# Two gated cross-attention layers on eight cores: scores before the first key projection, and new orders on all engines

## The chip, the cores and the metric

The kernel runs on 8 cores of one Trainium2 chip. Each core takes 4 of the 32 batches, with its own copy of all weights to load, and the cores do not exchange anything. The time is the device time in microseconds of the slowest core.

## The reference

x is 32 batches of 128 tokens with 256 features, and so is the context. Four residual steps follow each other; each normalises x over its features first:

```python
x = x + tanh(g_xattn[0]) * attention0(layernorm(x), ctx, ctx)      # 8 heads of 32, no projections
x = x + tanh(g_ffn[0])   * relu_ffn(layernorm(x))                  # 256 -> 64, 64 x 16 hidden, 64 -> 256
x = x + tanh(g_xattn[1]) * attention1(layernorm(x), ctx)           # 16 heads of 64; w_q, w_kv, w_out
x = x + tanh(g_ffn[1])   * experts(layernorm(x))                   # 32 routed (8 chosen) + 2 shared
```

attention0 is softmax(q k^T / sqrt(32)) v with q from the normalised x, and k and v the context itself. attention1 normalises again with gamma and beta, projects q, k and v, and projects the result with w_out. The expert step computes silu(h w_gate) * (h w_up), weights it per token and expert, and multiplies by w_down.

## The kernel before

All data of a core is on chip at once; the four batches are b = 0 to 3, and pairs of them p = 0, 1. Precise products are made in three passes (`three_passes`, L66 to L70): both factors are split into a high part (ScalarE, `w.high`, L256, `context_high`, L272) and a low part (GpSimd, `w.low`, L262, `context_low`, L276).

There is no loop over stages. Each engine has one list of steps written out by hand, and semaphores alone tie them together; an engine runs its list strictly in order. Only from the fifth expert on does a loop take over.

Steps that the text speaks of:
- **Loads**, all from SyncE (SP) in one list: pieces `x0` (x of batch 0 with small constants), `ctxT0` (the identity for transposes and the transposed context of batch 0), `b1` (context and x of batch 1), `x23`, `ctxT23`; the key weights in quarters (L239), the value weights in halves (L244), the context itself in pairs (L119), further constants (L124), then output weights `w.load(3)` and query weights `w.load(2)` (L236), then the experts (L1103).
- **First attention**: per batch `norm0.moments` and `apply` on VectorE (L181, L183, L201), the reciprocal deviation between them on GpSimd (L192, L195); `a0.transposed` on TensorE (L445), `queries` (copy, VectorE, L503), `mask_keys` (the context laid out per head, ScalarE L556 for batches 0 and 1, GpSimd L578 for 2 and 3), `scores` in two steps per batch (L462), `maxima` (L508), `exponentials` (L568), `transposed_probs` (L478), `copy_probs` (L541), `values` (L488), `copy_output` (L517), `turned_back` (L496), `output` and `residual` (L530, L548).
- **Projections** `proj.fill(i)`, i = 0 to 25, share two banks by turns; each is copied out by ScalarE for even i and by VectorE for odd i (`proj.copy`, L379, L381, L383). 0 to 3 are the keys of pair 0 from unsplit weights (L335), 4 to 7 values of pair 0, 8 to 11 keys of pair 1, then values, transposes of the normalised x (14 and 21, L324) and queries. `fill(i)` waits until the copy of i-2 is made.
- **Feed-forward**: `ffn.transposed`, `first_product`, eight times `hidden` (ScalarE, L660) and `second_sums` (VectorE, L671, L674), `last_product`.
- **Second attention**: eight steps u (a batch and half its heads): `scores` (L738), `maxima` (L801), `exponentials` (L839), `normalised` (L807, L809), `transposed_probs` (L753), copies (L815, L846), `values` (L772), `high_output` and `low_output` (L854, L820), `projected`.

A few small products of ones (`warm_up`, L132) keep TensorE busy until the first data is in.

Of the kernel before, what the change touches and what calls it, by code (L numbers as in the profile page):

```python
# [1255 lines left out]
def build(nc, a):  # L1256
    with ExitStack() as ctx:
# [3 lines left out]
        k = Shared(nc, a, sem, sb, ps)  # L1261
# [37 lines left out]
        router_bank = k.bank[4]  # L1299
# [31 lines left out]
        def _(pool):  # L1331
# [3 lines left out]
            w.low(pool, 0, 0)  # L1335
            norm0.inverse_deviation(pool, 2)
            norm0.inverse_deviation(pool, 3)
            a0.mask_keys_pool(pool, 2)
            w.context_low(pool, 0)
            w.low(pool, 1, 0)  # L1340
            w.low(pool, 1, 1)
            w.low(pool, 1, 2)
            a0.mask_keys_pool(pool, 3)
# [5 lines left out]
            k.gate_biases(pool)  # L1349
            w.low(pool, 0, 1)  # L1350
            norm1.inverse_deviation(pool, 0)
            w.low(pool, 0, 2)
            w.low(pool, 0, 3)
            w.low(pool, 0, 4)
            w.low(pool, 0, 5)
            norm1.inverse_deviation(pool, 1)
            w.low(pool, 0, 6)
            w.low(pool, 0, 7)
            ffn.hidden_biases(pool)
            w.low(pool, 3, 0)  # L1360
            w.context_low(pool, 1)
            w.low(pool, 3, 1)
            ffn.add_bias(pool, 0)
            norm1.inverse_deviation(pool, 2)
            ffn.add_bias(pool, 1)
            w.low(pool, 2, 0)
            ffn.add_bias(pool, 2)
            w.low(pool, 3, 2)
# [4 lines left out]
            w.low(pool, 2, 4)  # L1373
            w.low(pool, 2, 5)
            w.low(pool, 2, 6)
            w.low(pool, 3, 3)
            norm2.inverse_deviation(pool, 0)
            w.low(pool, 3, 4)
            w.low(pool, 3, 5)
            w.low(pool, 2, 7)  # L1380
            a1.add_bias(pool, 0)
            w.low(pool, 3, 6)
            ffn.add_bias(pool, 3)
            w.low(pool, 3, 7)
            norm2.inverse_deviation(pool, 1)
            ex.weights_low_third(pool, 0, 0)
            ex.weights_low_third(pool, 0, 1)
            a1.add_bias(pool, 1)
            ex.weights_low_third(pool, 0, 2)
            a1.add_bias(pool, 2)  # L1390
            norm3.inverse_deviation(pool, 0)
            router.low(pool, 0)
            ex.weights_low_third(pool, 1, 0)
            ex.weights_low_third(pool, 1, 1)
            norm3.inverse_deviation(pool, 1)
            a1.add_bias(pool, 3)
            ex.weights_low_third(pool, 1, 2)
            ex.weights_low_third(pool, 2, 0)
            norm3.inverse_deviation(pool, 2)
            ex.weights_low_third(pool, 2, 1)  # L1400
            router.low(pool, 1)
            ex.weights_low_third(pool, 2, 2)
            norm3.inverse_deviation(pool, 3)
            ex.weights_low_third(pool, 3, 0)
            router.low(pool, 2)
            ex.hidden_low(pool, 0)
# [4 lines left out]
            ex.weights_low_third(pool, 4, 2)  # L1411
            ex.hidden_low(pool, 1)
            ex.hidden_low(pool, 2)
            ex.weights_low(pool, 5)
# [11 lines left out]
        def _(dve):  # L1426
            k.set_ones(dve)
            norm0.moments(dve, 0)
            norm0.apply(dve, 0)
            norm0.moments(dve, 1)  # L1430
# [10 lines left out]
            a0.queries(dve, 3)  # L1441
            a0.inverse_sums(dve, 0)
            a0.maxima(dve, 1, 0)
            a0.copy_probs(dve, False, 0, 0)
            proj.copy(dve, False, 1)
# [4 lines left out]
            a0.inverse_sums(dve, 1)  # L1450
# [464 lines left out]
```

## Time and profile before

| | before |
|---|---|
| median of 3 runs | 257.65 us (257.16 to 275.62) |
| the profiled execution | 257.11 us; span of its slowest core 255.2 us |
| spans of the eight cores | 252.8 to 255.2 us |
| TensorE busy | 243.4 us, 95% of the span |
| VectorE, ScalarE, GpSimd busy | 179.7, 146.9, 123.4 us |
| moved from memory | 19.83 MB read, 0.52 MB written |

The span goes from the first to the last instruction of a core. Busy time is the union of an engine's instructions. PE is the tensor engine, DVE VectorE, ACT ScalarE, POOL GpSimd, SP SyncE, which only issues transfers here. Lines (L462) are lines of the kernel.

### The profile page before, as it was taken

To read this page: it belongs to the slowest core of one execution; us is meant where nothing else is said; L and a number is where in the kernel's file an instruction comes from. 1 tells how busy PE (TensorE), PEld (TensorE's weight loads), DVE (VectorE), ACT (ScalarE), POOL (GpSimd) and SP (SyncE) were. 2 spreads that over 40 slices of the span, in tenths; PEclk is the share of its full clock that TensorE was granted. 3 is DMA by queue.
4 is the path that set the end of the run, shared out by engine and by line. 5 is a ranking of instruction groups with operands and counts; after the bars stand their busy time and mean duration, and the time that the engine had idled before them with its cause. 6 is when DMAs were issued, how large, how long until landed. Compare 5 with 4: busy or idle time off the path is not lost.

```text
span 255.2 us, 4865 instructions; the slowest of 8 cores (252.8 to 255.2 us)
## 1 busy us (share of the span) xinstructions
PE 243.4 (95%) x1696; PEld 210.1 (82%) x1696; DVE 179.7 (70%) x385; ACT 146.9 (58%) x391; POOL 123.4 (48%) x140
## 2 busy tenths in 40 slices
PE   8599999899899999999999999999999999999994
PEld 6367769679797888998888888988898888888893
DVE  1495769875779998459784767677676868676776
ACT  3489898673899997262474535353535445353422
POOL 1479688781031131736789653534445353535202
PEclk9999999999999999999999999999999999999999
DMA  5971331000502000220334334242323333230002
GB/s 133 294 256 22 146 123 46 0 3 0 186 3 64 0 4 1 64 62 17 109 90 150 88 106 121 68 123 68 121 68 117 92 95 118 68 124 2 0 3 82
DMA packets 7799, 20.66 MB, mean 81 GB/s; under 512 B 864, under 2 KB 1632, under 8 KB 7520
## 3 DMA queue, kind: packets, MB, share of 16 engines
q1 hardware_dynamic: 7488, 20.09, 25.4%
q8 instruction: 14, 0.23, 0.3%
q10 hardware_dynamic: 288, 0.26, 0.3%
q14 instruction: 9, 0.07, 0.1%
HBM read 19.83 MB, written 0.52 MB: 80 GB/s over the span
## 4 chain that ended last, share of the span: by engine, by line
PE 85%; DVE 7%; DMA 3%; issue 1%; ACT 1%; DVEq 0%; SPq 0%; ACTq 0%
PE banks L68 23%; PE banks L70 22%; PE banks L69 22%; DMA attn_w_raw<-in_attn_keys 3%; PE banks L753 3%; PE banks L772 3%; PE banks L738 3%; PE banks L335 2%; PE banks L462 2%; PE banks L478 1%; DVE x_normed L201 1%; PE banks L488 1%; DVE f_g L674 1%; DVE block L1198 1%; PE banks L895 1%
## 5 line engine op out<-in xcount | busy, mean ns | idle before, releaser
L1157 POOL TENSOR_TENSOR w_low<-w_raw,w_high 128x768 fp32r<-128x768 f32 x29 | 53.7, 1853 | 52.0 <-ACT w_high L1120 52.0
L1135 ACT ACTIVATE gu_high<-gu 128x512 fp32r<-128x512 f32 (+1 forms) x35 | 21.5, 618 | 68.9 <-PE banks L70 63.3
L1198 DVE SCALAR_TENSOR_TENSOR block<-banks,combine,block 128x256 f32<-128x256 f32 x130 | 54.0, 478 | 1.7 <-PE banks L70 1.7
L70 PE MATMUL banks<-hT_low,w_high 128*128 128x512 f32 (+1 forms) x144 | 54.9, 381 | 0.0
L69 PE MATMUL banks<-hT_high,w_low 128*128 128x512 f32 (+1 forms) x144 | 54.7, 380 | 0.0
L68 PE MATMUL banks<-hT_high,w_high 128*128 128x512 f32 (+1 forms) x144 | 54.4, 378 | 0.1
L1167 DVE TENSOR_TENSOR gu<-silu,banks 128x512 f32<-128x512 f32 x34 | 23.4, 687 | 37.1 <-ACT silu L1127 37.0
L68 PE MATMUL banks<-w_high,gu_high 128*128 128x256 f32 x136 | 38.1, 280 | 0.5 <-DVE block L1198 0.5
L69 PE MATMUL banks<-w_high,gu_low 128*128 128x256 f32 x136 | 37.8, 278 | 0.0
L70 PE MATMUL banks<-w_low,gu_high 128*128 128x256 f32 x136 | 37.8, 278 | 0.0
L70 PEld LDWEIGHTS banks<-hT_low,w_high 128*128 128x128 f32 x144 | 27.1, 188 | 4.8
L68 PEld LDWEIGHTS banks<-hT_high,w_high 128*128 128x128 f32 x144 | 27.0, 188 | 4.4 <-DVE gu L1167 0.2
L69 PEld LDWEIGHTS banks<-hT_high,w_low 128*128 128x128 f32 x144 | 27.0, 188 | 4.2
L1120 ACT ACTIVATE w_high<-w_raw 128x768 fp32r<-128x768 f32 x34 | 28.5, 839 | 2.7 <-PE banks L70 2.7
L262 POOL TENSOR_TENSOR attn_w_low<-attn_w_raw,attn_w_high 128x256 fp32r<-128x256 f32 x32 | 23.2, 748 | 8.1 <-ACT attn_w_high L256 8.0
L68 PEld LDWEIGHTS banks<-w_high,gu_high 128*128 128x128 f32 x136 | 25.5, 188 | 2.0 <-DVE gu_low L1177 0.7
L69 PEld LDWEIGHTS banks<-w_high,gu_low 128*128 128x128 f32 x136 | 25.7, 189 | 1.3
L70 PEld LDWEIGHTS banks<-w_low,gu_high 128*128 128x128 f32 x136 | 25.6, 188 | 0.0
L839 ACT ACTIVATE probs<-banks,a_minus_max 128x128 f32<-128x128 f32 x64 | 22.8, 402 | 1.0 <-DVE a_minus_max L801 0.7
L1127 ACT ACTIVATE silu<-banks 128x512 f32<-128x512 f32 x34 | 20.3, 596 | 1.6 <-PE banks L70 1.6
L1177 DVE TENSOR_TENSOR gu_low<-gu,gu_high 128x512 fp32r<-128x512 f32 (+1 forms) x27 | 17.8, 663 | 0.0
L1151 POOL TENSOR_TENSOR w_low<-w_raw,w_high 128x256 fp32r<-128x256 f32 x15 | 10.8, 738 | 13.8 <-ACT w_high L1120 13.8
(154 smaller groups left out, 476.9 us busy)
## 6 DMA issues: line engine op xcount, KB each, us to landing
w_raw<-in_experts SPq DMA_DIRECT2D x34, 384.0 KB, 3.1
attn_w_raw<-in_attn_w SPq DMA_DIRECT2D x2, 1024.0 KB, 5.0
attn_w_raw<-in_attn_keys SPq DMA_DIRECT2D x4, 256.0 KB, 9.0
attn_w_raw<-in_attn_values SPq DMA_DIRECT2D x2, 512.0 KB, 10.3
constants_b<-in_pack_b SPq DMA_DIRECT2D x1, 607.0 KB, 11.3
ctx<-in_ctx SPq DMA_DIRECT2D x2, 256.0 KB, 9.4
block<-in_piece_b SPq DMA_DIRECT2D x1, 256.0 KB, 3.4
block<-in_piece_x SPq DMA_DIRECT2D x1, 256.0 KB, 8.1
```

The lines of the kernel that those rows point to most:

```text
L68: pe.matmul(out, ah, bh, start=first, stop=False)
L69: pe.matmul(out, al, bh, start=False, stop=False)
L70: return pe.matmul(out, ah, bl, start=False, stop=last)
L262: pool.tensor_tensor(self.l[c][:, at], self.raw[:, c % 2, at], self.h[c][:, at].bitcast(F32), ALU.subtract)\
L839: ins = act.activation(self.pr[:, par, hh, :], self.k.bank[2 * par + e][:, m * P:m * P + P], ACT.Exp, bias=self.nmax[:, par, e * 4 + m:e * ...
L1120: act.activation(self.wh[:, r, :], self.raw[:, e % RAW, :], ACT.Copy).then_inc(self.high_done, 1)
L1127: act.activation(self.silu[:, e % 2], self.BG[e % 2][:], ACT.Silu).then_inc(s["silu_done"], 1)
L1135: act.activation(self.gh[:, e % 2, t], self.gu[:, e % 2, t], ACT.Copy).then_inc(s["hi_done"], 1)
L1157: pool.tensor_tensor(self.wl[:, r, :], self.raw[:, e % RAW, :], self.wh[:, r, :].bitcast(F32), ALU.subtract)\
L1167: dve.tensor_tensor(self.gu[:, e % 2], self.silu[:, e % 2], self.BU[e % 2][:], ALU.mult)\
L1177: eng.tensor_tensor(self.gl[:, e % 2, t], self.gu[:, e % 2, t], self.gh[:, e % 2, t].bitcast(F32), ALU.subtract).then_inc(s["lo_done"], 1)
L1198: dve.scalar_tensor_tensor(xb, self.outputs(e, b), self.router.comb[:, b, e:e + 1], xb, ALU.mult, ALU.add)\
```

## The change

No operation of the computation is added or dropped; one more product of ones is run at the start. What changes is the order of the lists. The lists of SyncE and of TensorE's start:

```diff
         def _(sp):
-            k.load_piece(sp, 'b1')
             k.load_piece(sp, 'x0')
             k.load_piece(sp, 'ctxT0')
+            k.load_piece(sp, 'b1')
+            k.load_piece(sp, 'x23')
             w.load_keys(sp, 0)
-            k.load_piece(sp, 'x23')
             w.load_keys(sp, 1)
+            w.load_half(sp, 1, 0)
             k.load_piece(sp, 'ctxT23')
+            w.load_keys(sp, 2)
             k.load_context(sp, 0)
-            w.load_half(sp, 1, 0)
-            w.load_keys(sp, 2)
-            k.load_context(sp, 1)
             w.load_half(sp, 1, 1)
             w.load_keys(sp, 3)
             k.load_more_constants(sp)
             w.load(sp, 3)
+            k.load_context(sp, 1)
             w.load(sp, 2)
+            ex.load(sp, 0)
             ex.load(sp, 2)
             ex.load(sp, 1)
-            ex.load(sp, 0)
             ex.load(sp, 3)
...
         def _(pe):
             k.warm_up(pe, 7)
             a0.transposed(pe, 0)
+            k.warm_up(pe, 2)
+            a0.transposed(pe, 1)
             k.warm_up(pe, 1)
+            a0.scores(pe, 0, 0)
+            a0.scores(pe, 0, 1)
             proj.fill(pe, 0)
-            a0.scores(pe, 0, 0)
-            a0.transposed(pe, 1)
-            a0.scores(pe, 0, 1)
-            proj.fill(pe, 1)
             a0.transposed(pe, 2)
             a0.transposed(pe, 3)
             a0.scores(pe, 1, 0)
+            proj.fill(pe, 1)
             a0.transposed_probs(pe, 0, 0)
```

VectorE and ScalarE at the start:

```diff
             norm0.moments(dve, 0)
+            norm0.moments(dve, 1)
             norm0.apply(dve, 0)
-            norm0.moments(dve, 1)
             a0.queries(dve, 0)
             norm0.apply(dve, 1)
             norm0.moments(dve, 2)
             norm0.moments(dve, 3)
+            norm0.apply(dve, 2)
             a0.maxima(dve, 0, 0)
+            a0.queries(dve, 1)
+            norm0.apply(dve, 3)
             a0.maxima(dve, 0, 1)
-            norm0.apply(dve, 2)
-            norm0.apply(dve, 3)
-            a0.queries(dve, 1)
             a0.queries(dve, 2)
+            a0.maxima(dve, 1, 0)
             a0.queries(dve, 3)
...
         def _(act):
+            a0.mask_keys(act, 0)
+            a0.mask_keys(act, 1)
             w.context_high(act, 0)
-            a0.mask_keys(act, 0)
             w.high(act, 0, 0)
-            a0.mask_keys(act, 1)
+            a0.exponentials(act, 0, 0)
             proj.copy(act, True, 0)
+            w.high(act, 1, 0)
+            a0.exponentials(act, 0, 1)
             w.high(act, 0, 1)
```

Further on, the places that the prediction speaks of (TensorE at the end of the first attention, VectorE around the second norm, TensorE in the second attention, ScalarE at the first experts):

```diff
             proj.fill(pe, 6)
+            ffn.transposed(pe, 0)
             a0.values(pe, 2)
-            ffn.transposed(pe, 0)
+            ffn.first_product(pe, 0)
             a0.turned_back(pe, 2)
-            ffn.first_product(pe, 0)
+            proj.fill(pe, 7)
             a0.transposed_probs(pe, 3, 0)
             a0.transposed_probs(pe, 3, 1)
-            proj.fill(pe, 7)
+            proj.fill(pe, 8)
             a0.values(pe, 3)
-            proj.fill(pe, 8)
             a0.turned_back(pe, 3)
...
             ffn.residual(dve, 2)
+            ffn.residual(dve, 3)
             norm2.moments(dve, 2)
-            ffn.residual(dve, 3)
             norm2.moments(dve, 3)
-            proj.copy(dve, False, 19)
             norm2.apply(dve, 2)
             norm2.apply(dve, 3)
+            proj.copy(dve, False, 19)
             a1.maxima(dve, 0)
...
             proj.fill(pe, 25)
+            a1.scores(pe, 3)
             a1.transposed_probs(pe, 1)
-            a1.scores(pe, 3)
             a1.values(pe, 0)
             a1.scores(pe, 4)
+            a1.transposed_probs(pe, 2)
             a1.values(pe, 1)
-            a1.transposed_probs(pe, 2)
...
             ex.silus(act, 1)
             ex.hidden_high(act, 0)
+            ex.weights_high(act, 5)
             ex.hidden_high(act, 1)
             ex.silus(act, 2)
-            ex.weights_high(act, 5)
```

In the second attention the scores of steps 6 and 7 also move one or two places back, and values, transposes and projections change places in pairs. On ScalarE the conversions of weights (`w.high`, `ex.weights_high`), copies and exponentials change places in the same manner all through the first three layers. On GpSimd the masks come as batch 3 and then 2, behind the first two low parts; `ffn.add_bias`, `ffn.hidden_biases` and both norms of pair 0 of the feed-forward come ahead of the last three low parts of the key weights; and the low parts of output and query weights alternate in another way.

## Rows read from the trace of the kernel before

**Rows 1.** The page: busy us, share of the span and instructions of each engine.
```profile
PE 243.4 (95%) x1696; PEld 210.1 (82%) x1696; DVE 179.7 (70%) x385; ACT 146.9 (58%) x391; POOL 123.4 (48%) x140
```
**Rows 2.** Windows: stretch, length, busy PE, PEld, DVE, ACT, POOL, clock, DMA share, GB/s.
```profile
6.30:20.00 13.70, 10.55 (x59) 7.23 (x62) 8.52 (x20) 8.81 (x33) 8.11 (x13) 1.00 0.80 257
20.00:60.00 40.00, 38.03 (x281) 30.04 (x281) 30.16 (x70) 31.68 (x92) 30.55 (x50) 1.00 0.15 54
60.00:82.00 22.00, 20.21 (x217) 18.48 (x216) 16.28 (x24) 18.45 (x79) 4.37 (x7) 1.00 0.22 73
82.00:250.00 168.00, 167.84 (x1123) 148.99 (x1122) 121.07 (x264) 85.03 (x186) 77.89 (x61) 1.00 0.24 71
250.00:256.00 6.00, 1.65 (x12) 1.48 (x12) 2.72 (x7) 0.81 (x2) 1.43 (x2) 0.84 0.26 87
```
**Rows 3.** Spans and granted clocks of two more cores.
```profile
core 2: 254.3 us, clock 1.000
...
core 4: 253.4 us, clock 1.000
```
**Rows 4.** Timeline, slowest core, TensorE: start, us, operation, count, idle before and releaser.
```profile
6.75 0.41 PE L445 MATMUL banks<-block,x_normed 128*128 128x128 f32 x2 [0.45 <-DVE x_normed L201]
...
10.14 1.96 PE L335 MATMUL banks<-block,attn_w_raw 128*128 128x256 f32 x8 [2.55 <-DMA attn_w_raw<-in_attn_keys]
...
12.04 0.70 PE L462 MATMUL banks<-qT,a_qT 64*128 64x256 f32 x4
...
13.67 1.99 PE L335 MATMUL banks<-block,attn_w_raw 128*128 128x256 f32 x8
...
18.07 1.89 PE L335 MATMUL banks<-block,attn_w_raw 128*128 128x256 f32 x8
```
**Rows 5.** Loads, us to landing: slowest core's third to fifth, then cores 4's, 2's third.
```profile
block<-in_piece_ctxT SPq DMA_DIRECT2D x1, 192.0 KB, 3.3
...
attn_w_raw<-in_attn_keys SPq DMA_DIRECT2D x1, 256.0 KB, 7.9
...
block<-in_piece_x SPq DMA_DIRECT2D x1, 256.0 KB, 8.1
...
block<-in_piece_ctxT SPq DMA_DIRECT2D x1, 192.0 KB, 5.3
...
block<-in_piece_ctxT SPq DMA_DIRECT2D x1, 192.0 KB, 5.0
```
**Rows 6.** Timelines of TensorE: core 4's first and third key product, core 2's third.
```profile
7.97 1.97 PE L335 MATMUL banks<-block,attn_w_raw 128*128 128x256 f32 x8
...
16.25 1.89 PE L335 MATMUL banks<-block,attn_w_raw 128*128 128x256 f32 x8
...
16.07 1.89 PE L335 MATMUL banks<-block,attn_w_raw 128*128 128x256 f32 x8
```
**Rows 7.** Timeline of the slowest core, VectorE's first steps.
```profile
6.19 0.41 DVE L201 TENSOR_SCALAR x_normed<-block,n_mv,n_rstd 128x256 f32<-128x256 f32 x1 [1.01 <-POOL n_rstd L195]
...
6.52 0.42 DVE L181 BATCH_NORM_STATS2 n_stats<-block 128x6 f32<-128x256 f32 x1
...
7.01 0.18 DVE L183 BATCH_NORM_AGGREGATE n_mv<-n_stats 128x2 f32<-128x6 f32 x1
7.20 0.42 DVE L503 COPY a_qT<-banks 128x256 f32<-128x256 f32 x1
```
**Rows 8.** Timeline of the slowest core: two TensorE steps with waits before them.
```profile
78.45 1.09 PE L772 MATMUL banks<-probsT,v 128*64 128x128 f32 x16 [0.29 <-DVE a_oT_low L820]
...
79.82 1.09 PE L753 MATMUL banks<-block,probs 128*128 128x128 f32 x8 [0.28 <-DVE probs L809]
```
**Rows 9.** The same timeline around projection 19's copy and projection 21.
```profile
60.65 0.69 DVE L381 TENSOR_SCALAR qT<-banks 128x512 f32<-128x512 f32 x1 [0.55 <-PE banks L70]
61.26 0.73 DVE L201 TENSOR_SCALAR x_normed<-block,n_mv,n_rstd 128x256 f32<-128x256 f32 x2
...
62.13 0.63 PE L324 MATMUL banks<-block,x_normed 128*128 128x128 f32 x4
```

More of the change, by code:

```diff
@@ L1449, in _ @@
             a0.residual(dve, 0)
-            a0.inverse_sums(dve, 1)
             a0.copy_probs(dve, False, 1, 0)
             a0.maxima(dve, 2, 1)
+            norm1.moments(dve, 0)
+            a0.inverse_sums(dve, 1)
             proj.copy(dve, False, 3)
-            norm1.moments(dve, 0)
             a0.maxima(dve, 3, 0)
@@ L1459, in _ @@
             norm1.moments(dve, 1)
+            proj.copy(dve, False, 5)
             a0.inverse_sums(dve, 2)
             norm1.apply(dve, 0)
+            norm1.apply(dve, 1)
             a0.copy_probs(dve, False, 2, 0)
-            norm1.apply(dve, 1)
             a0.output(dve, 2)
             a0.residual(dve, 2)
-            proj.copy(dve, False, 5)
-            a0.copy_probs(dve, False, 3, 0)
-            a0.inverse_sums(dve, 3)
             ffn.second_sums(dve, 0, 0)
@@ L1471, in _ @@
             ffn.second_sums(dve, 0, 1)
-            proj.copy(dve, False, 7)
+            a0.copy_probs(dve, False, 3, 0)
             ffn.second_sums(dve, 0, 2)
             ffn.second_sums(dve, 0, 3)
-            norm1.apply(dve, 2)
+            proj.copy(dve, False, 7)
+            a0.inverse_sums(dve, 3)
+            ffn.second_sums(dve, 0, 4)
+            ffn.second_sums(dve, 0, 5)
             a0.output(dve, 3)
-            ffn.second_sums(dve, 0, 4)
             a0.residual(dve, 3)
@@ L1480, in _ @@
             proj.copy(dve, False, 9)
-            ffn.second_sums(dve, 0, 5)
             ffn.second_sums(dve, 0, 6)
+            norm1.apply(dve, 2)
             norm1.apply(dve, 3)
@@ L1516, in _ @@
             a1.maxima(dve, 2)
+            a1.normalised(dve, 1)
             a1.copy_probs0(dve, 0)
-            a1.normalised(dve, 1)
             proj.copy(dve, False, 25)
+            a1.maxima(dve, 3)
+            a1.normalised(dve, 2)
             a1.copy_probs0(dve, 1)
-            a1.maxima(dve, 3)
             a1.low_output(dve, 0)
-            a1.normalised(dve, 2)
             a1.maxima(dve, 4)
@@ L1659, in _ @@
             a1.exponentials(act, 0, 1)
+            proj.copy(act, True, 22)
             a1.exponentials(act, 1, 0)
-            proj.copy(act, True, 22)
             a1.exponentials(act, 1, 1)
@@ L1664, in _ @@
             a1.exponentials(act, 2, 0)
+            proj.copy(act, True, 24)
+            a1.exponentials(act, 2, 1)
+            a1.copy_probs1(act, 1)
             ex.weights_high(act, 0)
-            proj.copy(act, True, 24)
-            a1.copy_probs1(act, 1)
-            a1.exponentials(act, 2, 1)
             a1.high_output(act, 0)
@@ L1799, in _ @@
             a1.projected(pe, 1)
-            a1.scores(pe, 6)
             a1.values(pe, 2)
             a1.transposed_probs(pe, 4)
+            a1.scores(pe, 6)
+            a1.values(pe, 3)
+            router.transposed(pe, 0)
             a1.scores(pe, 7)
-            router.transposed(pe, 0)
-            a1.values(pe, 3)
             a1.projected(pe, 2)
+            a1.values(pe, 4)
             a1.transposed_probs(pe, 5)
-            a1.values(pe, 4)
             a1.projected(pe, 3)
+            a1.values(pe, 5)
             a1.transposed_probs(pe, 6)
-            a1.values(pe, 5)
             a1.projected(pe, 4)
+            a1.values(pe, 6)
             a1.transposed_probs(pe, 7)
-            a1.values(pe, 6)
             a1.projected(pe, 5)
+            a1.values(pe, 7)
             router.transposed(pe, 1)
-            a1.values(pe, 7)
-            router.logits(pe, router_bank, 0)
             a1.projected(pe, 6)
```

131 lines of the change are left out of this document (64 added, 67 removed).

## The prediction

> **What bounds the kernel now.** I read the totals first: on the slowest core the tensor engine is busy 243.4 of 255.2 us [rows 1]. So only its idle time can be won, 11.8 us. The windows show where that lies: 0.16 from 82 to 250 us, so nothing in the experts can gain; 3.59 after 250, which the change does not touch; 3.15 from 6.3 to 20; 1.97 from 20 to 60; 1.79 from 60 to 82 [rows 2]. The rest is before the first product. The timeline of the slowest core shows what sets it apart: it turns the first queries at 6.75, runs one warm-up product and then sits idle 2.55 us until the first quarter of the key weights is in, at 10.14; everything later is late by that [rows 4]. On core 4 the same product starts at 7.97 [rows 6]. The cores differ by their loads, and the slowest core is the time: cores 2 and 4 have spans of 254.3 and 253.4 [rows 3].
>
> 2% is 5.15 us, about what a measurement of this kernel can tell from no change. The three middle windows hold 6.9 us together, so a clear win needs three quarters of them.
>
> **The loads.** Two landings matter. Issued third, at 1.62, a piece landed after 3.3 us on the slowest core (B = 4.95) and after 5.3 us on core 4 (B = 6.9), 5.0 on core 2 (B = 6.6). The key quarter, fourth, took 7.9 us on the slowest core (10.0), and the fifth, issued at 2.56, took 8.1 (10.65) [rows 5]. So loads land in order of issue, with a stall of some us that hits one core later in the line than another. The change keeps the bytes ahead of its third load equal (132+192+256 KB, instead of 256+132+192), so the third now lands at the same B; but the third is now the piece with the context and x of batch 1, and the keys move from fourth to fifth.
>
> The Trainium skill (DMA: Bandwidth & Descriptors, "Anatomy of one DMA") fits a transfer as 2.0 us fixed plus its bytes at 436 GB/s. The trace disagrees: by that fit the first three loads (0.594 MB) would be in at about 4.1 us and the keys at about 4.7 (estimates from that page), where the rows have up to 6.9 and 10.0. By it no core would ever wait for keys, all cores would be like the best, and the sum below would come out near 256.0 instead of 257.7.
>
> **Start, part by part.** VectorE now takes the moments of batch 1 before it applies the norm of batch 0, so the first transposes wait for the third load. From a landing at B: moments 0.67 (6.52 to 7.19); apply, transpose and copy of the queries 1.43 (6.19 to 7.62); apply of batch 1 0.41; handoff to TensorE 0.15 (6.60 to 6.75); a warm-up product 0.47 (two matmuls at the 1.89 for 8 of the key products); two score steps with one transpose 1.63 (12.04 to 13.67): 4.8 us [rows 4, 7]. The two warm-up products between the transposes (0.94) lie beside the copy and the apply and cost nothing; their cover is that chain of 0.42 and 0.41 and its handoffs, and without it they would cost their 0.94. The masks come first on ScalarE and need the same load; two of them (0.89 each) are made by B+1.8, before the scores at B+3.5. The conversion of the context moved behind them feeds split products only, which come after 26 us: 0. So the first key product starts at B+4.8, or when the keys are in, if later.
>
> From first to third key product the slowest core took 10.14 to 18.07, 7.93 us; the 1.63 are now ahead of it, and 0.16 was idle. That leaves 6.15. The third key product then starts at B+10.95:
> - core 4: 17.85 instead of 16.25, +1.6; span 253.4 to 255.0 [rows 3, 6].
> - core 2: 17.55 instead of 16.07, +1.5; 254.3 to 255.8.
> - core 5, the slowest now: keys fifth, at 10.65, so 10.75+6.15 = 16.9; but its x of batches 2 and 3 land at 10.0, and moments twice (1.25), apply, a maximum, a copy and an apply (1.5) stand in that order on VectorE before the fourth transpose, at about 13.8, where TensorE is free at 13.0: 17.7 instead of 18.07, -0.4; 254.8.
> The wait on the slowest core is filled, but the others pay for work that used to run behind prompt keys. The slowest goes from 255.2 to about 255.8: **+0.6**. Bounds: with B = 4.95 everywhere the third key product is at 15.9 on all cores; the span is 238.2 longer than that on core 2 (254.3-16.07), so 254.1, **-1.1**. If a third load lands as late as the slowest core's fourth, B = 10.0, it is at 20.95, +2.9 on that core, 258.1, **+2.9**. I take +0.6, from the rows of the third load itself.
>
> **Loads further back.** Value weights, the third key quarter and the last context move by one or two places of some 0.65 us each (10.65 less 10.0). The values of batch 2 need that context after 32 us; its new place is behind the output weights, which SP issues at 23.7 once GpSimd has split the value weights, so that wait is now ahead of it on SP too. It is 256 KB behind 1024 KB; at the pace of the windows, up to 257 GB/s [rows 2], it is in by about 30: 0, cover some 2.8 us, beyond which each us costs one. The query weights wait on SP for the last key splits on GpSimd, which now stand behind the norm of batch 1 (1 us later, about 36); queries are projected at 55: 0. Expert 0 ahead of 2 and 1: their three buffers are free at once, 0.
>
> **Middle.** The 1.97 and 1.79 us of the windows are short waits: some 0.8 in four before 46, 0.79 at 51, about 1.1 at 65, 0.29 and 0.28 at 78 to 80 [rows 2, 8]. Transposing for the feed-forward ahead of the values of batch 2 covers one at 33; but the later copy of its output (key split first on ScalarE) makes a wait of about 0.5 before the last turn back of the first attention. I take 0 for 20 to 50, with ends of -0.8 (all four go) and +0.8 (the new one and its like on VectorE stay uncovered). The 0.79 and 1.1 hang on chains whose order is kept. Two places I can size. The copy of projection 19 now follows both applies of norm 2: applied from 61.26 in 0.73, they let it start at 62.0 instead of 60.65 and end at 62.7; projection 21, which reuses that bank and started at 62.13, must wait for it: **+0.6** [rows 9]. In the second attention, the scores of step 3 and the transposes of step 2 are each taken one place ahead, and the maxima and normalising with them; step 2's normalising, which released TensorE at 79.82, is done about 1.5 us sooner, and the low half of the output is waited for behind those transposes: **-0.57** [rows 8]. The rest of that stage had no idle time, and its new order moves step 6's scores 2 us later; followed through VectorE its transposes still find their input when TensorE gets there: 0, end +0.5. The experts: a weight conversion ahead of a hidden one on ScalarE, covered by the next expert's products: 0.
>
> **Sum.** The profiled execution took 257.11, 1.9 beyond its span; the median of runs is 257.65. 257.1 + 0.6 + 0.6 - 0.57 = **257.7**.
>
> **Rivals.**
> - *Faster, the loads are prompt.* All cores get their third load at 4.95 like the slowest core did, and keys by 9.9. Speaks for it: the stall struck that core late. Against: cores 2 and 4 had it in the third [rows 5]. The slowest span is then 254.1, 1.7 below the 255.8: 257.7-1.7 = 256.0. With part of the 0.8 of the middle, 255.4. This is also where the skill's fit would put it. Chance 0.22.
> - *Faster, the middle waits go.* The 0.8 at 33 to 45 go, and the 1.9 of chains shrink by half, because work around them is thinned: 257.7-1.75 = 256.0. For: many operations there are re-sorted. Against: VectorE is busy 30.16 of 40 us from 20 to 60 and ScalarE 31.68 [rows 2], in bursts without gaps, so its sum of work sets the pace. Chance 0.15.
> - *Slower, the chain hangs on the third load.* The moments of batch 1 hold VectorE, with the ready norm of batch 0 behind them; one core gets the third load as late as 10.0. It decides from B above 6.9 (the latest third load here), 1 us per us: 257.1+2.9 = 260.0 and more with +0.6 in the middle. Chance 0.13; to be over 262.3 it would need B of 12 or a second such wait.
> - *No effect at the start.* The keys land fifth so late on the slowest core that the scores only fill its wait, and each other core stays below: +0.0 to +0.3, 257.3. Chance 0.15.
> - My forecast, 257.7 within about 0.7: 0.35.
>
> The range takes the first two rivals to 255.4 and the third to 259.6. Faster by over 2% would need both faster rivals in full and more (0.02); slower by over 2% a load stall above any row here, or an unseen wait in the middle (0.04); 0.94 between. Outside the range I leave the upper part of the third rival and the lower tails of the first two, under 2 in 10.
>
> **What would show it.** In the profile after: score products before the first key product on every core; that product at B+4.8 with B the landing of the third load, near 11.5 on the late cores; no wait of 2.5 us for keys; spans of the cores closer together; a VectorE copy releasing TensorE near 62; no waits at 78 and 80. Wrong if the first transpose comes by 6.8 everywhere, if idle time of TensorE in the middle falls by over 1 us, or if it has gaps from 80 to 110.

## The result and the profile after

The changed kernel took 258.35 us (median of 19 runs, 257.7 upwards), the kernel before 257.6 us on the same chips (19 runs). The ratio is 1.0041, 95% interval 1.0027 to 1.0054. So the change costs 0.75 us by the medians and 0.7 to 1.4 us by the interval of the ratio, and is inside the 2% that I called no change. One run of the changed kernel (289.78 us) and two of the kernel before (about 275) were in a slower state that executions of either kernel can fall into; they count in the medians and not in the ratio. The forecast was 257.7, its range 255.4 to 259.6.

The execution that was profiled after the change took 259.76 us, at the upper end of its runs. Its page, then the spans of three cores and the windows of its slowest core, 6 (length, busy PE, PEld, DVE, ACT, POOL, granted clock, DMA share, GB/s):

```profile
PE 245.4 (95%) x1700; PEld 212.1 (82%) x1700; DVE 179.9 (70%) x385; ACT 147.1 (57%) x391; POOL 124.0 (48%) x140
```
```profile
core 2: 255.9 us, clock 1.000
...
core 4: 255.3 us, clock 0.999
...
core 6: 257.9 us, clock 0.993
```
```profile
8.00:10.00 2.00, 1.26 (x5) 1.11 (x6) 1.29 (x6) 1.62 (x4) 0.82 (x2) 0.75 0.93 271
10.00:12.80 2.80, 2.80 (x13) 1.81 (x13) 1.40 (x5) 0.00 (x0) 2.00 (x5) 0.57 1.04 342
...
20.00:60.00 40.00, 36.64 (x268) 28.55 (x267) 29.18 (x65) 32.20 (x96) 31.32 (x51) 1.00 0.18 61
60.00:82.00 22.00, 20.42 (x213) 18.72 (x214) 16.54 (x26) 16.38 (x70) 3.90 (x7) 1.00 0.16 55
82.00:125.00 43.00, 42.38 (x401) 38.09 (x398) 33.58 (x78) 29.60 (x103) 15.45 (x25) 1.00 0.11 36
125.00:250.00 125.00, 125.00 (x727) 110.12 (x726) 86.48 (x184) 57.34 (x91) 63.07 (x37) 1.00 0.29 87
```

TensorE runs 1700 matmuls where [rows 1] has 1696: the start has two more products of ones, of two matmuls each, and not one more as I wrote of the change. Against [rows 2]: TensorE's idle time from 20 to 60 us is 3.36 where it was 1.97, from 60 to 82 us 1.58 where it was 1.79, from 82 to 125 us 0.62. In the kernel before that last window held 0.10:

```profile
82.00:125.00 43.00, 42.90 (x388) 38.67 (x388) 34.37 (x83) 28.42 (x95) 17.50 (x27) 1.00 0.13 38
```

So the loss lies in the middle and a little of it behind the second attention, not in the experts. The list of TensorE's waits on core 6 (us in total, times, longest) names the places:

```profile
PE banks L445 <- DVE x_normed L201: 2.1, 1, 2.1
PE banks L324 <- DVE x_normed L201: 1.2, 1, 1.2
...
PE banks L68 <- DVE xT_low L406: 1.1, 1, 1.1
PE banks L496 <- ACT a_oT L517: 1.1, 1, 1.1
PE banks L623 <- DVE x_normed L201: 0.6, 2, 0.4
...
PE banks L886 <- DVE x_normed L201: 0.4, 1, 0.4
...
PE banks L324 <- DVE qT L381: 0.3, 1, 0.3
```

The first of them belongs to the start. The waits at L496 (1.1) and L886 (0.4) are new, those at L324 and L623 grew, and the one at L68 for `xT_low` is the 1.1 of before.

To compare cores that start at different moments I cut each core's span at five TensorE instructions. S is the start of the third key product (the 17th instruction of L335; 18.07 in [rows 4]), F the last product of the first feed-forward (L641), P the first transpose of projection 14 (L324), Q that of projection 21. The end of the second attention is read at the first silu (G). Lengths in us over the eight cores of one profiled execution each:

| | S | S to F | F to P | P to Q | Q to G |
|---|---|---|---|---|---|
| before | 15.3 to 18.1, mean 16.2 | 27.5 to 28.6 | 5.59 | 10.95 | 52.6 |
| after | 15.2 to 19.0, mean 16.2 | 28.2 to 28.8 | 6.01 | 11.12 | 52.4 or 53.0 |

The pieces from F on are the same on all cores to 0.02 us, but for Q to G after the change, which has one of two values; that is far finer than the medians.

The record also has the span of each core for every run. Over the runs that the ratios use, the mean span of a core is 255.6 us in the changed kernel (18 runs) and 254.3 in the kernel before (the 74 runs beside the experiments), known to about 0.1. I call it the mean core. It lost 1.2 us, more than the slowest core of a run, which went from 255.6 to 255.8 up to 256.6 on average.

### The profile page after: what moved, and what is told of

Same layout as the page of the kernel before. It is cut to its first block, busy times and chain, and to the rows that moved or that the text cites. A ratio compares the mean times of both kernels' runs of the same rounds, so it can differ in the third digit from the quotient of the medians.

```text
span 257.9 us, 4873 instructions; the slowest of 8 cores (254.2 to 257.9 us)
## 1 busy us (share of the span) xinstructions
PE 245.4 (95%) x1700; PEld 212.1 (82%) x1700; DVE 179.9 (70%) x385; ACT 147.1 (57%) x391; POOL 124.0 (48%) x140
## 4 chain that ended last, share of the span: by engine, by line
PE 80%; DVE 7%; DMA 5%; issue 3%; POOL 2%; DVEq 1%; ACT 1%; SPq 0%; ACTq 0%
PE banks L68 21%; PE banks L70 20%; PE banks L69 20%; PE banks L753 3%; PE banks L738 3%; PE banks L335 3%; PE banks L772 3%; DMA block<-in_piece_b 2%; DMA attn_w_raw<-in_attn_w 2%; DVE x_normed L201 2%; PE banks L462 2%; PE banks L132 1%; DVE block L1198 1%; DVEq L182 1%; POOL n_rstd L195 1%
## 5 line engine op out<-in xcount | busy, mean ns | idle before, releaser
L68 PE MATMUL banks<-hT_high,w_high 128*128 128x512 f32 (+1 forms) x144 | 54.5, 379 | 0.0
L68 PE MATMUL banks<-w_high,gu_high 128*128 128x256 f32 x136 | 38.1, 280 | 0.5 <-DVE block L1198 0.5
L68 PEld LDWEIGHTS banks<-hT_high,w_high 128*128 128x128 f32 x144 | 27.0, 188 | 4.4 <-DVE gu L1167 0.4
L68 PEld LDWEIGHTS banks<-w_high,gu_high 128*128 128x128 f32 x136 | 25.5, 188 | 2.1 <-DVE gu_low L1177 0.7
L1151 POOL TENSOR_TENSOR w_low<-w_raw,w_high 128x256 fp32r<-128x256 f32 x15 | 10.8, 742 | 16.8 <-ACT w_high L1120 16.8
```

The costliest lines, as they stand in the source:

```text
L68: pe.matmul(out, ah, bh, start=first, stop=False)
```

## The experiments

The diffs are against the changed kernel, where nothing else is said. The kernel before was run beside each; the three groups of runs had medians of 257.58, 257.43 and 257.63 for it.

**1. Only the loads and the start.** The lists are the changed ones up to the places named in the diff, about the first 20 us, and behind that those of before.

```diff
 # SyncE: as changed.  TensorE behind proj.fill(1), VectorE behind a0.maxima(1, 1),
 # ScalarE behind w.high(1, 3), GpSimd behind w.low(1, 7): lists of before, such as
+            a0.values(pe, 2)
             ffn.transposed(pe, 0)
-            a0.values(pe, 2)
```

> The lists of before, with the new order of loads and the new start of all engines alone (up to the second key projection on TensorE, the last split of the value weights on GpSimd, the conversion before it on ScalarE, the third maximum on VectorE). Theory 'the middle costs': between 20 and 125 us the changed kernel's TensorE idles 1.7 us more than before on every core looked at, so the start itself must have gained; without the new middle the time is 257.6-1.0, about 256.6, 1 us under the kernel before. Rival 'the start costs': the chain behind the third load carries the whole loss and this kernel takes as long as the changed one, 258.3.

Measured: 257.84 us (12 runs), ratio 1.0004 (0.9983 to 1.0025). S at 15.6 to 17.9, mean 16.4, everything from F to Q as before (5.59, 10.95). The mean core has 254.4 us. The start neither gains nor costs what can be measured; the 256.6 of the theory and the 258.3 of its rival both missed.

**2. Everything but the loads and the start.** The mirror image of 1.

```diff
 # SyncE and the starts of all lists: as before, such as
+            k.load_piece(sp, 'b1')
             k.load_piece(sp, 'x0')
             k.load_piece(sp, 'ctxT0')
-            k.load_piece(sp, 'b1')
```

> The changed kernel with the loads and the start of before. Theory 'the middle costs': the waits from 20 to 125 us stay (3.4 us idle from 20 to 60 instead of 2.0, 0.6 instead of 0.1 from 82 to 125), so 257.6+1.7, about 259.2, above both kernels. Rival 'the start costs': 257.6, as before.

Measured: 258.43 us (12 runs), ratio 1.003 (1.0014 to 1.0045), S to F 28.1 to 29.0, F to P 6.01, the mean core 255.7. The whole loss comes with the later orders. The time lies between the theory's 259.2 and the rival's 257.6.

**3. The middle put back**, all lists from there to projection 20 (about 20 to 60 us).

```diff
             ffn.hidden(act, 0, 3)
-            ffn.hidden(act, 0, 4)
-            ffn.hidden(act, 0, 5)
             a0.copy_output(act, 3)
...
-            w.low(pool, 3, 4)
             w.low(pool, 2, 5)
-            w.low(pool, 3, 5)
-            norm2.inverse_deviation(pool, 0)
             w.low(pool, 2, 6)
-            a1.add_bias(pool, 0)
+            w.low(pool, 3, 3)
+            norm2.inverse_deviation(pool, 0)
```

> The changed kernel with the orders of before on all four engines from 20 to 60 us (from the third key product to projection 20), start, loads and second attention as changed. Theory 'middle and late share the loss': from the third key product to the last product of the feed-forward 27.5 to 27.9 us on cores with prompt loads (28.2 in the changed kernel), from there to projection 14 5.59 instead of 6.01: the time falls by about 0.8, to 257.6. Rival 'the late orders carry it': 258.3.

Measured: 257.4 us (12 runs), ratio 1.0001 (0.9982 to 1.002), the mean core 254.4. S to F 27.5 to 28.5 and F to P 5.59, both as before; P to Q stays 11.12. The middle carries the loss.

**4. The late orders put back**, all lists from projection 21 on.

```diff
             ffn.residual(dve, 2)
-            ffn.residual(dve, 3)
             norm2.moments(dve, 2)
+            ffn.residual(dve, 3)
             norm2.moments(dve, 3)
+            proj.copy(dve, False, 19)
             norm2.apply(dve, 2)
             norm2.apply(dve, 3)
-            proj.copy(dve, False, 19)
```

> The changed kernel with the orders of before on all four engines from projection 21 on. From projection 14 to 21 10.95 us instead of 11.12, from there to the end 193.1 instead of 193.5. Theory 'middle and late share the loss': 258.3-0.5, about 257.8. Rival 'the late orders carry it': 257.6 or below; rival 'the middle carries it': 258.3.

Measured: 258.43 us (13 runs), ratio 1.0032 (1.0017 to 1.0046). P to Q is 10.95 again and Q to G 52.6; the time does not show it, as the rival that the middle carries the loss had it. On the slowest core what the late orders take and give cancels to within the measurement. The mean core, at 255.2, is 0.4 shorter than in the changed kernel, so they do cost something there.

**5. The copy of the first attention's output sooner.**

```diff
             ffn.hidden(act, 0, 3)
-            ffn.hidden(act, 0, 4)
-            ffn.hidden(act, 0, 5)
             a0.copy_output(act, 3)
             proj.copy(act, True, 8)
+            ffn.hidden(act, 0, 4)
+            ffn.hidden(act, 0, 5)
```

> The changed kernel with one edit on ScalarE: the copy of the last output of the first attention, and the copy of projection 8 behind it, come before hidden steps 4 and 5 of the feed-forward instead of after them. Theory: the 1.08 us that TensorE waits there for that copy go, and little comes back: about 257.4. Rival 'displaced': the hidden steps are then late by the two copies (1.0 us), the second sums with them, and the wait before projection 14 (1.2 us) grows by as much: 258.3, no change.

Measured: 259.77 us (6 runs; 259.37 over the 4 that the ratio takes), ratio 1.0074 (1.0054 to 1.0093). The waits of its core 6:

```profile
PE banks L68 <- DVE kT L383: 1.0, 1, 1.0
...
PE banks L496 <- ACT a_oT L517: 0.5, 1, 0.5
```

The wait before the turn back is halved, and a wait of 1.0 for VectorE's copy of keys takes its place, since VectorE stands with the sums of hidden steps 4 and 5 ahead of that copy and ScalarE now delivers those later. S to F grew to 28.6 to 29.2 and F to P stays 6.0, so the wait did not move to projection 14 as the rival had it. The wait is a place in a chain, not a fault of one instruction.

**6. The moments of batch 1 behind the first apply.**

```diff
             norm0.moments(dve, 0)
-            norm0.moments(dve, 1)
             norm0.apply(dve, 0)
+            norm0.moments(dve, 1)
```

> The changed kernel with one edit on VectorE: the moments of batch 1 after the norm of batch 0 is applied, as before the change. Theory 'third load': the first transposes no longer wait for the third load and start by 6.5 us on every core; the second ones still need it, so the key projection comes only some 0.3 us earlier on late cores; 258.0 to 258.2, and no stretch of lower clock after a gap of 2 us. If the chain through the first transposes is the price of the start, 257.4.

Measured: 258.45 us (12 runs), ratio 1.003 (1.0017 to 1.0042). Where the third load lands after 6 us, the first key product comes 3.98 us behind it instead of 4.26; the mean S is 15.95. The first transposes start at 6.1 to 7.3 us, not by 6.5 on every core. The mean core has 255.3, some 0.2 less; the median does not follow.

**7. The second norm's deviation ahead of three low parts on GpSimd.**

```diff
             w.low(pool, 2, 4)
+            norm2.inverse_deviation(pool, 0)
             w.low(pool, 3, 4)
             w.low(pool, 2, 5)
             w.low(pool, 3, 5)
-            norm2.inverse_deviation(pool, 0)
```

> The changed kernel with one edit on GpSimd: the reciprocal deviation of the second norm's first pair is taken ahead of two low parts (of the output weights and the query weights) instead of behind them. Theory: that backlog makes projection 14 wait 1.20 us instead of 0.79; with the edit last product to projection 14 is 5.59 again, time -0.4. Rival: VectorE's chain (residuals, moments, second sums) makes that wait, 6.01 stays.

Measured: 258.68 us (4 runs), ratio 1.0052 (1.0032 to 1.0071). F to P stays 6.0 on seven cores. GpSimd's backlog ahead of the norm is not what makes the stretch longer; that theory fell. VectorE takes up the first apply of norm 2 at F+4.72 on every core of this kernel, of the changed one and of the kernel before, so it is not held up there. What differs is when the second apply ends: at F+5.45 on all cores before, at F+5.86 on all cores after. On the eighth core here, where both applies run beside subtractions of GpSimd, they take 0.99 and 0.82, end at F+6.46, and F to P is 6.60.

**8. The last key splits sooner**, so that the query weights are issued earlier.

```diff
             norm1.inverse_deviation(pool, 0)
+            w.low(pool, 0, 5)
             norm1.inverse_deviation(pool, 1)
+            w.low(pool, 0, 6)
+            w.low(pool, 0, 7)
             ffn.add_bias(pool, 1)
             w.low(pool, 3, 0)
-            w.low(pool, 0, 5)
-            w.low(pool, 0, 6)
-            w.low(pool, 0, 7)
...
-            ffn.copy_input(act, 0)
             w.high(act, 0, 3)
+            ffn.copy_input(act, 0)
```

> The changed kernel with the last three low parts of the key weights ahead of the bias of batch 1 and the first low part of the output weights on GpSimd, as before the change, and the last high part of them on ScalarE one place earlier. The query weights are then issued some 1.5 us sooner. Theory 'late load': their first conversion on ScalarE no longer waits for the load and the stretch from the third key product to the last product falls from 28.2 to about 27.9. Rival 'no load in it': 28.2 stays, 258.3.

Measured: 258.38 us (5 runs), ratio 1.0038 (1.0022 to 1.0055). The query weights are issued 17.1 us after S instead of 18.2, and S to F is 27.9 to 28.2, F to P 6.01. The later load is not the cause of the loss, or only of 0.1 to 0.2 us of it.

**9. VectorE's applies of norm 2 without GpSimd beside them.** What experiment 7 left open showed when I laid VectorE and GpSimd over each other. First VectorE, then GpSimd of core 2 in the changed kernel (start, length, operation, count):

```profile
49.44 1.14 DVE L201 TENSOR_SCALAR x_normed<-block,n_mv,n_rstd 128x256 f32<-128x256 f32 x2
```
```profile
49.56 0.86 POOL L262 TENSOR_TENSOR attn_w_low<-attn_w_raw,attn_w_high 128x256 fp32r<-128x256 f32 x1 [0.28 <-ACT attn_w_high L256]
```

The same in experiment 3, core 2:

```profile
48.14 0.73 DVE L201 TENSOR_SCALAR x_normed<-block,n_mv,n_rstd 128x256 f32<-128x256 f32 x2
```
```profile
46.89 0.70 POOL L195 TENSOR_TENSOR n_rstd<-n_veps,minus_half 128x2 f32<-128x2 f32 x1
49.38 0.72 POOL L262 TENSOR_TENSOR attn_w_low<-attn_w_raw,attn_w_high 128x256 fp32r<-128x256 f32 x1 [1.79 <-ACT attn_w_high L256]
```

Two applies take 0.73 us where GpSimd waits for ScalarE, and 1.14 where it subtracts beside them: 0.41 more, and the stretch is 0.42 longer. With the middle of before, GpSimd stands in front of ScalarE's late conversion of the piece (3, 2), a quarter of the output weights, at that moment, 1.79 us, and so out of VectorE's way. The experiment keeps it out on purpose:

```diff
+    def applied(self, pool, b):
+        pool.wait_ge(self.xn_ready, b + 1)
...
             norm2.inverse_deviation(pool, 0)
+            norm2.applied(pool, 1)
```

> The changed kernel, but GpSimd takes up no work between its second norm's first inverse deviations and the end of both applies: a wait for the applies on VectorE is added behind norm2.inverse_deviation(0). Theory 'beside each other': in the changed kernel the second apply of norm 2 takes 0.82 us with a GpSimd subtraction (L262) beside it, 0.41 where GpSimd is idle, in the kernel before; that is the 0.42 by which the stretch from the last product of the first feed-forward (first L641) to the first transpose of projection 14 grew, 5.59 to 6.01. Expected: both applies 0.41, stretch 5.59 to 5.62, time 257.95. Rival 'order': the stretch is longer for the place of the input's copy and of the query weights' conversions on ScalarE, and the apply's length does no harm: it stays at 6.0, 258.35.

Measured: 257.89 us (10 runs), ratio 1.0025 (0.9997 to 1.0052). On all eight cores both applies take 0.41 and end at F+5.45. The added method moves lines by 3. VectorE, GpSimd and TensorE of its core 2:

```profile
50.17 0.73 DVE L204 TENSOR_SCALAR x_normed<-block,n_mv,n_rstd 128x256 f32<-128x256 f32 x2
```
```profile
50.98 0.74 POOL L265 TENSOR_TENSOR attn_w_low<-attn_w_raw,attn_w_high 128x256 fp32r<-128x256 f32 x1 [0.95 <-DVE x_normed L204]
```
```profile
51.22 0.66 PE L327 MATMUL banks<-block,x_normed 128*128 128x128 f32 x4 [0.95 <-ACT v L382]
```

F to P falls to 5.76 and P to Q to 10.94, together 0.43 less, as much as the apply gained; that I had it all in the first of the two stretches was wrong. Ahead of P TensorE now waits for ScalarE's copy of values instead, and the 0.27 that it waited behind P for VectorE's copy of values is gone. The median is 0.46 below the changed kernel's, but the two were measured beside different groups of runs, and their intervals overlap; the time alone would not show the gain. The mean core does: 255.2 against 255.6.

**10. Only ScalarE's middle order put back.**

```diff
             a0.copy_output(act, 3)
-            proj.copy(act, True, 8)
             w.high(act, 2, 0)
...
-            w.high(act, 3, 2)
...
             proj.copy(act, True, 12)
+            w.high(act, 3, 2)
```

> The changed kernel with ScalarE's order of the kernel before from 20 to 60 us; all other engines as changed. Theory: the 1.08 us before the last turn back of the first attention is ScalarE's copy of the output behind two more hidden steps, so with ScalarE's old order the stretch from the third key product to the last product of the first feed-forward goes from 28.2 to 27.5 to 27.7 and the time to about 257.7. Rival: TensorE's and VectorE's new orders carry it, the stretch stays at 28.2 or grows, time 258.3 or more. On the 6.01 stretch behind it: 'beside each other' expects 6.0, since GpSimd's order is kept; 'order on ScalarE' expects 5.6.

Measured: 267.71 us (4 runs), ratio 1.0395 (1.0366 to 1.0425). S to F is 30.5 to 31.7, F to P 10.8, P to Q 12.7 to 13.2. Neither theory had that. Its core 4, TensorE's list of waits, then GpSimd and VectorE:

```profile
PE banks L324 <- DVE x_normed L201: 6.0, 1, 6.0
```
```profile
53.96 2.08 POOL L262 TENSOR_TENSOR attn_w_low<-attn_w_raw,attn_w_high 128x256 fp32r<-128x256 f32 x3 [5.22 <-ACT attn_w_high L256]
```
```profile
57.13 1.53 DVE L201 TENSOR_SCALAR x_normed<-block,n_mv,n_rstd 128x256 f32<-128x256 f32 x2 [4.32 <-POOL n_rstd L195]
```

ScalarE's old list converts the piece (3, 2) only after projection 12; GpSimd's new list wants it sooner and stands in front of it for 5.22 us with the second norm's deviation behind it, VectorE waits 4.32 for that, TensorE 6.0. This run says how lists are tied together, and says nothing of the 0.7 us it was made for. The two applies take 1.53 there, both beside GpSimd.

**11. Only VectorE's middle order put back.**

```diff
             norm1.apply(dve, 0)
-            norm1.apply(dve, 1)
             a0.copy_probs(dve, False, 2, 0)
+            norm1.apply(dve, 1)
...
+            proj.copy(dve, False, 5)
             a0.copy_probs(dve, False, 3, 0)
             a0.inverse_sums(dve, 3)
             ffn.second_sums(dve, 0, 0)
```

> The changed kernel with VectorE's order of the kernel before from 20 to 60 us. Theory that ScalarE carries the loss: the wait before the last turn back stays near 1.08, the stretch from the third key product to the last product of the first feed-forward at 28.2, time 258.3. Rival: the sums of the hidden steps that VectorE now takes ahead of the output of batch 3 hold ScalarE's hidden steps back: the stretch goes to 27.5 to 27.7, time 257.7.

Measured: 262.51 us (4 runs), ratio 1.0191 (1.0161 to 1.0221). S to F is 32.0 to 33.0, with waits of 1.7 and 1.7 us for VectorE's copy of values and ScalarE's copy of the output; F to P stays 6.01. Both theories were wrong on the first stretch. The unchanged 6.01 is one more point for GpSimd: VectorE's order does not set it.

**12. The kernel before, with GpSimd held back in two places** (diff against the kernel before).

```diff
             norm1.inverse_deviation(pool, 3)
+            norm1.applied(pool, 3)
...
             norm2.inverse_deviation(pool, 0)
+            norm2.applied(pool, 1)
```

> The kernel before, with GpSimd held back behind norm1.inverse_deviation(3) and norm2.inverse_deviation(0) until the applies that need them are done. In the kernel before the last apply of norm 1 takes 0.96 beside GpSimd and TensorE waits 0.26 for it at 44.2. Theory 'beside each other': it takes 0.41, that wait goes, and the stretch from third key product to the transpose of projection 14 shrinks by about 0.26, less up to 0.2 for GpSimd's later subtractions: 257.4 against 257.6. Rival: what GpSimd does later costs more than the apply gains, 257.7 to 258.1.

Measured: 258.54 us (12 runs), ratio 1.0036 (1.0017 to 1.0054). The apply of batch 3 takes 0.41 instead of 0.96 on all cores and S to F shrinks from 27.5 to 27.05 where it was shortest; but F to P grows from 5.59 to 6.3 and P to Q from 10.95 to 11.5 or 12.2. The rival was right on the cause, that what GpSimd then does later is waited for, and too low on the price, 257.7 to 258.1. No version here beats the kernel before; experiments 1 and 3 equal it.

## Why the prediction was right, and where it was not

The time was in the range, and the sign of the sum (a little slower than the profiled 257.1, no clear effect) came out. That it came out so close is in good part luck. None of the four terms had its measured size: the start +0.6 and about 0, the middle 0 and +1.1, the copy +0.6 and +0.17, the second attention -0.57 and +0.36 or -0.21. Their errors cancelled. One step failed.

**Loads: the third one held, the query weights did not.** The third landing was at 5.2 to 6.4 us on seven cores (4.95 to 6.9 in [rows 5]) and at 7.59 on core 6; the keys came fifth and no TensorE row waits for them. The Trainium skill's fit (DMA: Bandwidth & Descriptors, "Anatomy of one DMA") would have the third in at about 4.1, an estimate from that page. That section of the Trainium skill gives the fit for one transfer issued by GpSimd. Here several go out behind each other from SyncE, and no core of any profile here had the third before 4.96. The rival of prompt loads fell with it.

I had 0 for the query weights, which are issued 18.2 us after S instead of 16.6. But ScalarE's first conversion of them waits for the landing, by 0.2 to 1.4 us on four cores before and by 0.2 to 1.7 on six after. The longest S to F after, 28.84, is on the core with the 1.7. Experiment 8 puts what the later issue costs the other cores at about 0.1.

**Start: the mechanism right, the size too large.** The score steps precede the first key product on every core and the wait of 2.5 is gone. I had put that product at B+4.8 and the third at B+10.95. It came at B+4.26 to B+4.49 on seven cores, 4.26 or 4.27 on five of them, and the third 5.70 later, B+9.96, where I had 6.15. That is one us less, and against +1.5 on the cores with prompt keys it makes +0.5 or nothing: the mean S of all cores is 16.2 in both kernels. The term of +0.6 on the slowest core is about 0, as experiment 1 shows; the rival "no effect at the start" was right there. Core 6 of the profiled execution is a case of its own (timeline of TensorE: start, length, operation, count, idle before):

```profile
8.74 0.45 PE L445 MATMUL banks<-block,x_normed 128*128 128x128 f32 x2 [2.13 <-DVE x_normed L201]
...
10.70 0.63 PE L445 MATMUL banks<-block,x_normed 128*128 128x128 f32 x2
...
12.11 1.25 PE L462 MATMUL banks<-qT,a_qT 64*128 64x256 f32 x8
13.29 1.99 PE L335 MATMUL banks<-block,attn_w_raw 128*128 128x256 f32 x8
...
18.99 1.25 PE L335 MATMUL banks<-block,attn_w_raw 128*128 128x256 f32 x5
```

TensorE idled 2.13 us for the late landing, and then had a granted clock of 0.75 and 0.57 in the two windows shown above, mostly the 1.2 GHz level: two transposes took 0.63 instead of 0.45, the first key product came at B+5.7. That is the third rival (a late third landing) at a B of 7.59, with 1.4 us of clock on top that I had not priced.

**Middle, 20 to 50: the step that failed.** I took 0, with ends of -0.8 and +0.8. It was +0.7 and +0.42, 1.1 on cores whose query weights are prompt, above the upper end. Its first part I had seen and mis-sized: the wait before the last turn back of the first attention, 0.5 in the prediction, is 1.08. The gaps before F are 0.40, 0.14, 1.08 and 0.19 on core 2 after, and 0.24, 0.35, 0.31 and 0.20 on core 2 of experiment 3, 1.81 against 1.10. They do not add up to the stretch: S to F is 28.31 and 27.87 on these two cores, 0.44 more, since the same 216 matmuls between the gaps cover 0.27 less by the trace. The 0.40 is itself an apply beside GpSimd: the second of norm 1 takes 0.71 where it took 0.41 before. In experiment 8 it takes 0.41 again and the wait is 0.1, but the next wait grows from 0.14 to 0.36, and little is won. The second part I had ruled out with "the 0.79 and 1.1 hang on chains whose order is kept". The order of the chain is kept, but the work beside it is not. The wait grew from 0.79 to 1.20, because a subtraction of GpSimd that was held up by ScalarE before now runs beside VectorE's second apply. Experiment 9 shows that for the 0.41. The rival that the middle waits go fell with this. For the 0.7 only the place is shown (experiments 3 and 5); which single move makes it stays open, as the lists of the engines can't be put back one by one (experiments 10 and 11).

**Copy of projection 19: right place, a third of the size.** I had +0.6; P to Q grew by 0.17, in all cores. VectorE did both applies and then the copy, as said, and TensorE waited for it (timelines of both on core 6):

```profile
63.03 0.74 DVE L201 TENSOR_SCALAR x_normed<-block,n_mv,n_rstd 128x256 f32<-128x256 f32 x2 [1.10 <-POOL n_rstd L195]
63.68 0.68 DVE L381 TENSOR_SCALAR qT<-banks 128x512 f32<-128x512 f32 x1
```
```profile
64.42 0.66 PE L324 MATMUL banks<-block,x_normed 128*128 128x128 f32 x4 [0.26 <-DVE qT L381]
```

The applies start 1.13 us before TensorE is ready for the transposes (64.16), in [rows 9] 0.87 before them; so the copy ends 0.26 late and not 0.6. A wait of 0.09 for the apply was there before, which leaves the 0.17.

**Second attention: -0.57 came, and 0.36 or more went back.** The two waits of [rows 8] are gone. New are 0.20 and 0.26 us for steps of L753, where my text had "the rest of that stage 0, end +0.5", and on five cores 0.37 before L886. The two at L753 lie at 80.72 and 103.43 us on core 6: gaps from 80 to 110 were one of the signs that I had named for being wrong, and it appeared, if small. Q to G is 52.4 on three cores (0.2 less than before) and 53.0 on five (0.4 more). What divides them is one apply of the third norm. VectorE and GpSimd on core 1 (53.0), then on core 4 (52.4):

```profile
108.81 0.98 DVE L201 TENSOR_SCALAR x_normed<-block,n_mv,n_rstd 128x256 f32<-128x256 f32 x1 [0.93 <-POOL n_rstd L195]
```
```profile
108.91 0.73 POOL L937 TENSOR_TENSOR hT_low<-hT,hT_high 128x256 fp32r<-128x256 f32 x1
```
```profile
109.59 0.41 DVE L201 TENSOR_SCALAR x_normed<-block,n_mv,n_rstd 128x256 f32<-128x256 f32 x1 [0.93 <-POOL n_rstd L195]
```
```profile
109.69 0.91 POOL L937 TENSOR_TENSOR hT_low<-hT,hT_high 128x256 fp32r<-128x256 f32 x1
```

VectorE's record starts 0.10 ahead of GpSimd's on both cores. On core 4 VectorE gets through first, in 0.41, and GpSimd takes 0.91; on core 1 GpSimd gets through first, in 0.73, and VectorE takes 0.98. The difference, 0.57, is that between 53.0 and 52.4.

**The sum.** 257.1 + 0 (start) + 1.1 (middle) + 0.17 (copy) + 0.36 or -0.21 (second attention) would give 258.2 to 258.7; the median is 258.35. As a difference the terms are 1.06 to 1.63, more than the 0.75 between the medians, because before the change cores whose query weights landed late had 28.3 to 28.6 from S to F, and on them the new order costs nothing there (28.2 to 28.8 on all). That this levels the difference on the slowest core is read from the table, and the spans on record fit it: the mean core lost 1.2 us, the slowest core 0.9 to 1.0, and the cores of one run lie 2.1 us apart where it was 2.5 to 2.8. No run isolates it.

One term is in neither sum, the landing of the last store of the output. The last issue on ScalarE, its size and the time to its landing on core 4, before and then after:

```profile
out_x<-block ACTq DMA_DIRECT2D x1, 128.0 KB, 1.8
```
```profile
out_x<-block ACTq DMA_DIRECT2D x1, 128.0 KB, 2.7
```

It took 1.7 to 2.0 us on all 24 cores of the profiles of the kernel before and of experiments 1 and 12, and 2.3 to 2.8 on four of eight cores after; in each other experiment one to eight cores had over 2.1. That is up to 1.0 us at the end of a core's span. What makes it longer stays open.

## What to carry to other kernels

When orders are rearranged, price not only the chain whose order changes but what VectorE and GpSimd now do at the same moment: an elementwise step of 0.4 us became one of 0.8 to 1.0 here, and a wait that looks like waste may be what keeps the two apart. Lists written by hand for several engines are one object: putting one of them back cost 4 and 9 us where putting all of them back gained 0.9. And a wait filled on the one late core is worth nothing if the filling is the same work that the other cores had hidden.

## What the runs showed of the hardware that I had not expected

- **VectorE and GpSimd take turns.** The apply (one input of 128x256 f32, result in the same on-chip memory) takes 0.36 to 0.42 us alone. Where a GpSimd instruction of some 0.73 is ahead of it, it takes 0.67 to 0.99, and up to 1.37 beside a longer one (core 0 before: the apply from 11.89 to 13.26, GpSimd's L276 from 11.73 to 13.11). It then ends some 0.15 us after GpSimd's instruction: on core 2 after at 50.58, GpSimd's at 50.42. GpSimd's subtraction takes 0.73 alone and 0.86 to 0.92 where VectorE is ahead. The Trainium skill (SBUF — State Buffer, "SBUF: two separate sides") says that the two engines share a pair of ports, which an instruction of either that needs it holds to its end while the other waits. The trace agrees for the most part: on cores 1 and 4 above the two take 0.98 and 1.01 together, where side by side would be 0.73 and one wholly behind the other 1.14. The starts in the trace do not tell which goes first: VectorE's is 0.10 ahead on both cores, and GpSimd gets through first on core 1.
- **An idle gap of TensorE costs clock in some executions only.** 2.13 us idle on core 6 after were followed by granted clocks of 0.75 and 0.57 and 1.4 us lost; 2.55 us idle on the slowest core before [rows 2, 4] were not, its clock stayed 1.00.
- **The experts have two exact paces.** From the seventh to the last silu a core needs 111.60 us or 112.86, nothing between, at the same granted clock within 0.01. The slower one was on 0 of 8 cores in the profile before, on 1 after, and on 1 or 2 in eight of the twelve experiments, numbers 1 and 12 among them, whose experts are those of the kernel before. So it does not come with the change; what picks it stays open.
